# Order and queues of the first loads, and of the blend softmax, in a recurrent-conditioner, attention and expert layer

## The diff under test

The constants' one semaphore becomes three: time constants, tables, blend. The sync queue loads the input first, then the small weight, then the tables. The time constants, the blend and one bias go to ScalarE's queue. ScalarE and VectorE make the input's halves and the small weight's halves ahead of the constants. The context decay is masked before the softmax is finished; the blend's transposes go behind the context product, into another bank (`dense[1]`), and their copy to `blend_rows` behind the split of the first gate weight. VectorE's split of the second half of the gate weight (`piece_lo(dve, 2)`) moves ahead of the wait for the modulation's sigmoid.

```diff
-        const_loads = (
-            (cst[:], table[:, 0:first_col]),
-            (lagged[:, 0:AT["m_out"][1] - first_col], table[:, first_col:AT["m_out"][1]]),
+        tau_loads = (
             (neg_sp[:, 0:D], tau.partition_broadcast(P)),
             (neg_sp[:, D:D + 1], tau_ctx.partition_broadcast(P)),
             *((neg_sp[D * q:D * q + D, D + 1:D + 2], tau.rearrange("(d a) -> d a", a=1)) for q in range(4)),
-            (blend, blend_t),
-            (bn1_col, bn1.rearrange("(d a) -> d a", a=1)),
         )
+        table_loads = (
+            (cst[:], table[:, 0:first_col]),
+            (lagged[:, 0:AT["m_out"][1] - first_col], table[:, first_col:AT["m_out"][1]]),
+        )
+        blend_loads = ((blend, blend_t), (bn1_col, bn1.rearrange("(d a) -> d a", a=1)))
...
         def constants_scalar(act):
-            act.wait_ge(cst_in.sem, 16 * len(const_loads))
+            act.wait_ge(tau_in.sem, 16 * len(tau_loads))
...
             act.wait_ge(sp_step.sem, 4)
+            act.wait_ge(table_in.sem, 16 * len(table_loads))
...
         def constants_vector(dve):
-            dve.wait_ge(cst_in.sem, 16 * len(const_loads))
+            dve.wait_ge(tau_in.sem, 16 * len(tau_loads))
...
+            dve.wait_ge(sp_exp.sem, 1)
+            dve.tensor_tensor(decay_ctx[:], decay_ctx[:], set_up_table("m_ctx"), ALU.mult).then_inc(dve_step.sem, 1)
+
+        def constants_vector_rest(dve):
...
-            dve.tensor_tensor(decay_ctx[:], decay_ctx[:], set_up_table("m_ctx"), ALU.mult).then_inc(dve_step.sem, 1)
...
+        def blend_out(dve):
             dve.wait_ge(pe_step.sem, 1)
-            dve.tensor_copy(blend_rows[:], y_bank[:]).then_inc(dve_step.sem, 1)
+            dve.tensor_copy(blend_rows[:], dense[1][:]).then_inc(dve_step.sem, 1)
 
         def constants_tensor(pe):
-            pe.wait_ge(dve_step.sem, 8)
+            pe.wait_ge(dve_step.sem, 9)
             for c in range(CH):
-                last = pe.transpose(y_bank[:, cols(c)], blk_f[:, cols(c)], ident)
+                last = pe.transpose(dense[1][:, cols(c)], blk_f[:, cols(c)], ident)
...
                 if t == 0:
                     if b == 0:
-                        pe.wait_ge(dve_step.sem, 9)
+                        pe.wait_ge(dve_step.sem, 3)
...
             if t == 0:
+                constants_tensor(pe)
                 pe.wait_ge(vec_in.sem, 16 * len(vector_loads))
-                pe.wait_ge(dve_step.sem, 13)
...
+                if t == 0 and e == 1:
+                    pe.wait_ge(dve_step.sem, 13)
...
+            if t == 0:
+                act.wait_ge(blend_in.sem, 16 * len(blend_loads))
             act.activation(h1[:], t_bank[:], ACT.Gelu, bias=bn1_col, scale=1.0 / WS).then_inc(h1_done.sem, 1)
...
                               repeated(bn2_rows[:], 1, G), ALU.add).then_inc(mod_pre.sem, 1)
+            if t == 0:
+                piece_lo(dve, 2)
             wait(dve, modt_sig, t, 1)
...
             @block.sync
             def _(sp):
-                for dst, src in const_loads:
-                    sp.dma_start(dst, src).then_inc(cst_in.sem, 16)
+                sp.dma_start(xt_in[:, 0], x_t[0]).then_inc(xt_load.sem, 16)
                 load_piece(sp, 0)
-                sp.dma_start(xt_in[:, 0], x_t[0]).then_inc(xt_load.sem, 16)
+                for dst, src in table_loads:
+                    sp.dma_start(dst, src).then_inc(table_in.sem, 16)
                 sp.dma_start(x_in[:], x[0]).then_inc(x_load.sem, 16)
...
             def _(pe):
-                constants_tensor(pe)
                 front(pe, 0)
...
             def _(act):
+                for dst, src in tau_loads:
+                    act.dma_start(dst, src).then_inc(tau_in.sem, 16)
+                for dst, src in blend_loads:
+                    act.dma_start(dst, src).then_inc(blend_in.sem, 16)
+                scalar_x(act, 0)
+                piece_hi(act, 0)
                 constants_scalar(act)
-                piece_hi(act, 0)
-                scalar_x(act, 0)
                 piece_hi(act, 1)
...
             def _(dve):
+                vector_x(dve, 0)
+                piece_lo(dve, 0)
                 constants_vector(dve)
-                piece_lo(dve, 0)
-                vector_x(dve, 0)
+                constants_vector_rest(dve)
                 piece_lo(dve, 1)
-                for t in range(1):
-                    vector_front(dve, t)
-                piece_lo(dve, 2)
+                blend_out(dve)
+                vector_front(dve, 0)
                 vector_block(dve, 0, 0)
```

More of the change, by code:

```diff
@@ L219, in blocks @@
             return ap.rearrange("p (k i) -> p k i", i=n)
-        cst_in, vec_in, z0 = sem("cst_in"), sem("vec_in"), sem("z0")
+        tau_in, table_in, blend_in, vec_in, z0 = (sem(k) for k in ("tau_in", "table_in", "blend_in", "vec_in", "z0"))
         w_in = [sem(f"w_in{i}") for i in range(6)]
@@ L286, in constants_vector @@
             dve.wait_ge(sp_step.sem, 3)
+            dve.wait_ge(table_in.sem, 16 * len(table_loads))
             dve.tensor_tensor(decay_blk[:].rearrange("p (k d) -> p k d", d=D),
@@ L289, in constants_vector @@
                               repeated(neg_sp[:, 0:D], 1, NL), ALU.mult).then_inc(sp_step.sem, 1)
+            dve.wait_ge(blend_in.sem, 16 * len(blend_loads))
             bl = blend.rearrange("p (c d) -> p c d", d=D)
@@ L295, in constants_vector @@
             dve.tensor_tensor(bl, bl, red_b, ALU.subtract).then_inc(dve_step.sem, 1)
+            dve.wait_ge(sp_exp.sem, 1)
+            dve.tensor_tensor(decay_ctx[:], decay_ctx[:], set_up_table("m_ctx"), ALU.mult).then_inc(dve_step.sem, 1)
+        def constants_vector_rest(dve):
+            bl = blend.rearrange("p (c d) -> p c d", d=D)
+            red = stats[:, 0, 0:CH]
+            red_b = repeated(red, 2, D)
             dve.wait_ge(act_step.sem, 3)
             dve.tensor_reduce(red, bl, AX_X, ALU.add).then_inc(dve_step.sem, 1)
-            dve.wait_ge(dve_step.sem, 3)
+            dve.wait_ge(dve_step.sem, 4)
             dve.reciprocal(red, red).then_inc(dve_step.sem, 1)
-            dve.wait_ge(dve_step.sem, 4)
+            dve.wait_ge(dve_step.sem, 5)
             bl4 = blk_f[:].rearrange("p (c r d) -> p c r d", c=CH, r=4)
```

## The program it belongs to

```python
ctx    = causal_ema(x, tau_ctx)                       # decay exp(-softplus(tau))
wg     = sigmoid(concat([x, ctx]) @ Wg.T + bg)
gated  = x * wg
h1     = gelu(x @ Wn1.T + bn1)
mod    = 0.5 + sigmoid(h1 @ Wn2.T + bn2)              # 32 columns, one per time constant
traces = causal_ema(gated * mod[..., d], tau_raws[d]) # for 32 d
temporal = sum_d traces[d] * softmax(blend, axis=0)[d]
gate   = sigmoid(temporal @ Wtemp.T + btemp)
soma   = gelu(x @ Wsoma.T + bsoma)
out    = layernorm((soma * gate) @ Wout.T) * gamma + beta
# then: x + random-feature attention of out; then an adapter and 8 experts (top 2)
```

## Baseline

| | before |
|---|---|
| median of 3 runs | 2904.96 us (2902.83 to 2905.34) |
| profiled execution | 2904.06 us |
| its span in the trace | 2902.1 us |
| granted TensorE clock, mean | 0.979 of full |
| busy: PE, DVE, ACT, POOL | 2763.2, 1917.4, 1196.0, 905.8 us |

### One profiled run, no edit

One profiled execution on the slowest core, in us unless ns is written; L12 is line 12 of the kernel. 1 busy time (PEld: TensorE's weight loads), 2 busy tenths in 40 slices (PEclk: granted clock), 3 DMA queues, 4 the chain that ended last, 5 costly groups with the idle time before them and its releaser, 6 DMA issues.

```text
span 2902.1 us, 50403 instructions
## 1 busy us (share of the span) xinstructions
PE 2763.2 (95%) x19668; PEld 1587.3 (55%) x19668; DVE 1917.4 (66%) x4193; ACT 1196.0 (41%) x2292; POOL 905.8 (31%) x918
## 2 busy tenths in 40 slices
PE   6999999986999999999996699999999999999998
PEld 3444444442555555555553466666666666666665
DVE  6666676664557667666767676677676767666763
ACT  6454444443433323332333444444444444444441
POOL 2555554443035445434544111111011111111100
PEclk9999999998999999999998799999999999999999
DMA  4001110001534435344433544444443444444431
GB/s 176 30 17 43 44 42 32 15 15 43 190 103 128 108 96 151 99 110 113 125 100 117 142 95 107 99 110 104 94 113 85 115 98 106 92 108 99 104 65 15
DMA packets 257244, 264.53 MB, mean 91 GB/s; under 512 B 198864, under 2 KB 199712, under 8 KB 252272
## 3 DMA queue, kind: packets, MB, share of 16 engines
q1 hardware_dynamic: 221072, 170.77, 22.0%
q0 software_dynamic: 26720, 73.76, 10.7%
q10 hardware_dynamic: 9216, 16.78, 1.5%
HBM read 175.24 MB, written 42.34 MB: 75 GB/s over the span
## 4 chain that ended last, share of the span: by engine, by line
PE 68%; DVE 3%; issue 1%; ACT 1%; DMA 1%; POOL 0%; SPq 0%; DVEq 0%; ACTq 0%; POOLq 0%
PE a_bank L88 24%; PE e_bank L2170 20%; PE e_bank L2124 19%; PE a_bank L1516 1%; PE a_bank L1532 1%; DVE s_w L1120 1%; DVE e_ys L2268 1%; PE a_bank L1576 0%; PE a_bank L1280 0%; PE a_bank L1551 0%; PE a_bank L1583 0%; ACT s_w L1106 0%; DVE s_w L1307 0%; DMA e_xs<-e_x_rows 0%; DMA s_w<-in_WkT_dram 0%
## 5 line engine op out<-in xcount | busy, mean ns | idle before, releaser
L2170 PE MATMUL e_bank<-s_w,e_hh 128*128 128x512 f16 x3072 | 725.5, 379 | 1.7 <-DVE e_ys L2268 1.3
L2124 PE MATMUL e_bank<-e_xs,s_w 128*128 128x256 f16 x5376 | 655.8, 274 | 37.5 <-DMA e_xs<-e_x_rows 31.6
L2124 PEld LDWEIGHTS e_bank<-e_xs,s_w 128*128 128x128 f16 x5376 | 527.5, 98 | 185.9 <-DMA e_xs<-e_x_rows 33.8
L2170 PEld LDWEIGHTS e_bank<-s_w,e_hh 128*128 128x128 f16 x3072 | 300.0, 98 | 284.9 <-DVE e_ys L2268 3.3
L88 PE MATMUL a_bank<-s_w 128*128 128x512 f16 x1536 | 341.6, 379 | 2.0 <-DVE s_w_sum_area L1711 2.0
L1141 POOL COPY s_take<-s_slot_sb 128x4 int32<-128x4 int32 x16 | 4.0, 248 | 866.4 <-DVE e_x_rows L2106 863.3
L88 PEld LDWEIGHTS a_bank<-s_w 128*128 128x128 f16 x1536 | 149.0, 98 | 169.6 <-issue 2.4
L2256 DVE CAST e_hh<-e_hf 128x512 f16<-128x512 f32 x256 | 108.7, 425 | 152.8 <-ACT e_hf L2224 89.1
L929 POOL TENSOR_TENSOR c_acc<-c_acc,c_lagged 128x448 f32<-128x448 f32 (+6 forms) x224 | 178.4, 797 | 61.2 <-DVE c_lagged L817 40.5
L2258 DVE TENSOR_TENSOR e_hh<-e_hf,e_hh 128x512 f16<-128x512 f32 x256 | 177.3, 693 | 8.8
L88 PE MATMUL a_bank<-s_stage,s_w 128*128 128x512 f16 x768 | 176.3, 379 | 0.0
(11 more groups left out here) (277 smaller groups left out, 4665.4 us busy)
## 6 DMA issues: line engine op xcount, KB each, us to landing
s_stage<-in_experts_dram SPq DMA_DIRECT2D x128, 512.0 KB, 4.3
c_xt_in<-in_x_t_dram SPq DMA_DIRECT2D x8, 1024.0 KB, 7.6
c_x_in<-in_x_dram SPq DMA_DIRECT2D x8, 1024.0 KB, 4.7
cond_t<-c_prod_h SPq DMA_DIRECT2D x8, 1024.0 KB, 3.9
s_w<-cond_t SPq DMA_DIRECT2D x32, 256.0 KB, 3.8
a_xr<-in_x_dram SPq DMA_DIRECT2D x32, 256.0 KB, 4.1
out_dram<-a_xo ACTq DMA_DIRECT2D x32, 256.0 KB, 2.1
tokens<-a_y ACTq DMA_DIRECT2D x32, 256.0 KB, 2.4
```

The source lines that it names most:

```text
L2124: last = pe.matmul(out, w1[:, j, a, c, w, :], xs[:, k, b, x, c, :], start=(start and n == 0), stop=(n == 5), skip_group_check=not start)
L2170: last = pe.matmul(bank[4 + q][:], hh[:, f % 4, a, q * P:q * P + P], w2[:, f, w, :], start=(f == 0 and i == 0), stop=(f == FC - 1 and i == 2))
```

## Expected

The prediction took the start-up chain to the dense product, then the gate's second half, as limits: 9.7 + 3 - 2, about 10.5 us, taken as 10, giving 2895.0 us, within 2890.0 to 2900.0 us.

## Timing with the edit

The edit hardly moved the run time (-0.29%).

| | before | after |
|---|---|---|
| median of 8 runs each | 2904.94 us (2902.83 to 2905.89) | 2896.04 us (2893.54 to 2899.12) |
| ratio, 95% interval | | 0.9971 (0.9960 to 0.9982) |
| profiled execution, its span | 2904.06, 2902.1 us | 2897.30, 2895.5 us |
| granted TensorE clock, mean | 0.979 | 0.980 |

The change makes the kernel 8.9 us faster (2904.94 - 2896.04). The profiled execution is one of the slower ones of the changed kernel, so its span shows only 6.6 us.

A forecast was written before the change was run, and what follows sets the result against it.

The forecast's parts named there:

- The input early: Start of kernel: input, loaded first, there at about 6 us; dense product starts at about 11 instead of 20.73 us.
- The constants ready by 14 to 15 us: ScalarE and VectorE: softplus chain and context decay run meanwhile, ready by 14 to 15 us, when the dense product ends.
- The head start carried whole to the gate: Dense product's 9.7 us gain enters the sum whole; should reach the end unless a later wait takes it back.
- The split ahead of the sigmoid: Gate's second half: VectorE's 2.50 us split of the second gate weight, ahead of the sigmoid wait, worth about 3 us.
- The transposes and the copy of the blend: Four transposes and the copy of the blend rows, now in the stretch before the gate's second half, cost about 2 us.
- The sum: Whole kernel: 9.7 + 3 - 2, or about 10.5 us gained, of which 10 is taken.
- The way to the other side: Time constants queue until about 24 us, context product starts near 28 us, kernel about 2908 us; chance of slower 0.04.

## Looking back

### Why the prediction was right, and which step of it failed

The main cause of the 8.9 us: with the input loaded first and its halves made ahead of the constants, the dense product is finished (17.24 us) before ScalarE has split the first gate weight (20.66 us), and the context product is done to its last 0.1 us when ScalarE comes to evict it. So ScalarE no longer waits for TensorE: the gelu runs at 21.97 instead of 25.45 us, and the evictions take 1.57 us less, which brings ScalarE to the second gate weight 5.05 us earlier; and VectorE splits that weight's lower half ahead of its wait for the sigmoid, which is worth 2.94 us more. Together that is 8.0 us at the gate's second half (29.16 instead of 37.17 us). With this split alone put back the kernel took 2899.83 us, 3.8 us more than the changed one. With the new loads alone it took 2909.52 us, with the new order of the engines alone 2900.55 us, against 2896.04 us with both and 2904.9 us with neither: the load order pays only with the engine order. The reason for both halves is that before, the input landed only at 13.7 us and stood behind the constants in ScalarE's order as well: moved ahead in that order alone, its split began at 13.86 us, and loaded early alone, at 19.34 us.

- **The input early.** Forecast: dense product at about 11 us, 9.7 us earlier. Measured: 12.03 us, 8.7 us earlier. ScalarE began the split at 6.85 us rather than at 6: its own issuing of loads and a table load ended at 6.82 us, and the sync queue, which waits for the same input, went on at 6.84 us, so the load was hardly there before.
- **The constants ready by 14 to 15 us.** This failed at the mask of the context decay. The time constants landed in time for ScalarE to start at 11.29 us, and the decay before its mask was ready at 15.04 us, but the blend and the bias, behind them on ScalarE's queue, came only at 17.9 us (the bias took 13.0 us, before 4.5 us), and VectorE's mask stood behind that wait: 18.43 us. The Trainium skill, "DMA: Bandwidth & Descriptors", section "Issuing engines are not separate DMA queues", says that transfers from ScalarE, sync and GpSimd run on the same 16 DMA engines and interleave. This trace agrees: the four small time-constant loads took a median of 6.5 us from ScalarE's queue beside the large loads, and 3.7 us ahead of them on the sync queue. What the prediction missed here cost nothing that the traces show by way of TensorE: with the mask moved ahead of that wait (2895.30 us, not told apart by time) the context product started 1.7 us earlier and the gate's second half 0.2 us, and the blend had landed as much earlier in that run. By way of ScalarE, which waited for the same blend, it cost about 1 us, as the next point shows.
- **The head start carried whole to the gate.** This is the mis-sized term: 9.7 us entered the sum, 5.05 us arrived. ScalarE's split of the first gate weight, which starts at 18.77 us as against 18.67 us before, stands between: that weight landed at 17.8 us (issue 3.53 + 14.3), and the exponential of the late blend stands ahead of it. With the blend loaded at the head of the sync queue the kernel took 2895.11 us, not told apart by time; the dense product began 1.5 us later and the gate's second half 1.1 us earlier, with ScalarE waiting 1.61 us for the weight. So the head start had that much to spare, and the blend and then the weight's landing set the chain. The premise that what the dense product gains reaches the end failed here.
- **The split ahead of the sigmoid.** Forecast 3 us, measured 2.94 us (from ScalarE's half of the weight to VectorE's 5.10 us before, 2.16 us after).
- **The transposes and the copy of the blend.** Forecast to cost 2 us in this stretch, they cost at most 0.2, as read from the trace: VectorE reached the split at 26.62 us, and ScalarE's half of it had ended only at 26.40 us. This is inside the 2.16 us above. With the new engine order but the old loads, VectorE did wait 0.92 us for the transposes.
- **The sum.** 5.05 + 2.94 is 8.0 us at the gate's second half, where the forecast had 9.7 + 3 - 2. That is 10.7, which it gave as about 10.5 and took as 10. One term was 4.65 us too large and one cost about 1.8 us too large, and they partly cancelled. A further 0.93 us came from a term that the sum had at nothing: behind a shorter wait (1.79 instead of 3.93 us) the gate's second half ran at full clock, 2.76 instead of 4.23 us; then VectorE, now the later one, made TensorE wait 1.56 instead of 0.80 us ahead of trip 0. So the first transposes of trip 0 come 8.94 us earlier, and the median of eight runs 8.9 us. That the forecast of 9.9 us came so near is in part luck.
- **The way to the other side.** The forecast's rival had the time constants stand behind the input and the weights until about 24 us. The small loads did land late, but the time constants were there at 11.29 us, ahead of the dense product's start at 12.03 us.

The profiled execution of the changed kernel gives part of the 8.94 us back. Windows of the kernel before (us, busy time of TensorE, its weight loads, VectorE, ScalarE and GpSimd, granted clock, DMA share, GB/s):

```profile
32.00:45.00 13.00, 9.07 (x35) 3.67 (x34) 7.55 (x10) 7.53 (x11) 1.36 (x1) 0.87 0.09 38
56.00:66.00 10.00, 9.20 (x62) 6.70 (x61) 9.29 (x13) 9.73 (x14) 3.11 (x2) 1.00 0.18 47
```

and of the kernel after:

```profile
20.00:32.00 12.00, 10.21 (x64) 6.50 (x64) 10.81 (x22) 9.63 (x13) 0.00 (x0) 1.00 0.93 394
32.00:45.00 13.00, 13.00 (x62) 5.89 (x61) 11.17 (x12) 12.84 (x17) 5.71 (x3) 1.00 0.00 1
56.00:66.00 10.00, 9.15 (x43) 3.78 (x44) 6.41 (x13) 3.19 (x6) 2.44 (x4) 0.83 0.44 184
```

The gate's second half (37.17 us before, 29.16 us after) is at full clock now, and the start of trip 0, behind the 1.56 us wait, partly at half: from the gate matmuls behind the first transposes to the first state products it took 4.84 us (57.31 to 62.15), before 3.24 us. From there on the lead is about 7 us: the first output product starts at 128.6 instead of 135.9 us, and the span is 6.6 us shorter. Three kernels that differ from the changed one in the loads or the mask alone had the same wait of 1.56 to 1.57 us and stayed at full clock there, so the half clock does not come with every such wait; how often the changed kernel pays it in the untraced runs stays open.

### What to carry to other kernels

An earlier load pays only as far as the engine that uses it comes to it: look at what stands ahead of it in that engine's order, and change both together. Follow a head start through each engine's program order to the first step that does not move, here ScalarE's split of the first gate weight (18.67 us before, 18.77 us after), and count only what passes it. An operation placed behind a wait that it does not need is cheap to find (one pair of rows, upper half to lower half); moving it was worth 2.94 us of the 8.0 us at the gate.

### What the runs showed of the hardware

- A load of 0.5 KB took 13.0 us to land from ScalarE's queue behind the time constants and beside megabyte loads, 4.5 us ahead of them on the sync queue; 64 KB took 11.2 instead of 3.9 us. At the head of the sync queue, ahead of the input, the two took 3.9 and 2.5 us.
- The twelve matmuls of the gate's second half ran at full clock (2.4 GHz; 2.76 or 2.77 us) behind waits of 1.52, 1.52, 1.79 and 1.88 us in four kernels, and lost 1.4 to 1.7 us, partly at half clock (1.2 GHz; 4.15, 4.23 and 4.45 us, granted clock 0.63 to 0.65 over them), behind waits of 3.49 and twice 3.93 us in three others. They began at full clock and fell about a microsecond in: in the kernel before, the granted clock was 1.00 from 37 to 38 us and 0.50 from 39 to 41 us. Half clock came behind shorter waits too: in the context product behind 2.15 us (5.44 instead of 3.81 us) with the split put back, and at the start of trip 0 behind 1.56 us in the changed kernel.
